# A second layer normalisation moved from VectorE to ScalarE in a GELU and projection stage

**Profiler page.** One profiled execution on the slowest core, in us unless ns is written; L12 is line 12 of the kernel. 1 busy time (PEld: TensorE's weight loads), 2 busy tenths in 40 slices (PEclk: granted clock), 3 DMA queues, 4 the chain that ended last, 5 costly groups with the idle time before them and its releaser, 6 DMA issues. The chain is left out here.

```text
span 6673.1 us, 102974 instructions
## 1 busy us (share of the span) xinstructions
PE 3088.7 (46%) x32420; PEld 2698.7 (40%) x32421; DVE 4560.0 (68%) x9184; ACT 2108.5 (32%) x3521; POOL 2010.8 (30%) x1654
## 2 busy tenths in 40 slices
PE   4622001110023433666666666664999763266500
PEld 3522001110023333566666666663666652255500
DVE  7687999888267777777777777776444557622266
ACT  4643001110000000555555555553544331122200
POOL 3032000000745000555555555550000017600076
PEclk8855555555555555666666666666999885599955
DMA  3000000000158988111111111121000001266522
GB/s 108 0 4 25 0 0 0 0 0 13 49 173 295 312 303 284 35 36 36 36 36 36 36 36 35 36 34 27 0 0 0 11 30 51 67 174 174 158 74 72
DMA packets 325889, 465.96 MB, mean 70 GB/s; under 512 B 50799, under 2 KB 253861, under 8 KB 304820
## 3 DMA queue, kind: packets, MB, share of 16 engines
q1 hardware_dynamic: 139972, 280.29, 13.0%
q0 software_dynamic: 62192, 110.85, 6.7%
q10 hardware_dynamic: 123648, 73.94, 3.6%
HBM read 354.47 MB, written 107.16 MB: 69 GB/s over the span
## 5 line engine op out<-in xcount | busy, mean ns | idle before, releaser
L1107 POOL DMA_INDIRECT su_got<-unit_rows,su_src x768 | 1069.8, 1393 | 1340.5 <-DVEq L1254 593.8
L1122 PE MATMUL su_ps_t<-ident_b,su_hot 128*128 128x128 bf16 x6144 | 733.1, 308 | 599.4 <-DVE su_hot L1213 504.4
L1122 PEld LDWEIGHTS su_ps_t<-ident_b,su_hot 128*128 128x128 bf16 x6144 | 625.6, 163 | 680.3 <-issue 512.3
L1174 ACT ACTIVATE su_turned<-su_ps_t 128x1024 bf16<-128x1024 bf16 x768 | 740.7, 1016 | 59.7 <-PE su_ps_t L1122 59.7
L996 PE MATMUL ro_ps<-parts,ro_hot 128*128 x5120 | 289.7, 234 | 449.8 <-DVE ro_hot L1023 449.8
L1213 DVE TENSOR_TENSOR su_hot<-su_places,su_local 128x2048 bf16<-128x2048 bf16 x384 | 470.4, 1225 | 38.0
L648 PE MATMUL so_ps<-const,so_keys 128*128 128x128 f32 x448 | 78.9, 358 | 883.8 <-DVEq L611 775.2
L996 PEld LDWEIGHTS ro_ps<-parts,ro_hot 128*128 128x128 bf16 x5120 | 264.9, 127 | 474.7 <-issue 473.7
L739 POOL DMA_INDIRECT fi_probe<-sorted_keys,fi_chunk_idx x129 | 122.3, 948 | 1075.1 <-DVEq L824 1034.3
L648 PEld LDWEIGHTS so_ps<-const,so_keys 128*128 128x128 f32 x448 | 75.3, 192 | 887.2 <-DVEq L611 776.8
L2516 POOL DMA_INDIRECT cl_got<-expert_results,place x256 | 257.0, 1004 | 577.8 <-PEq L2472 500.1
(11 more groups left out here) (426 smaller groups left out, 7451.2 us busy)
## 6 DMA issues: line engine op xcount, KB each, us to landing
ro_lows<-src_low SPq DMA_DIRECT2D x160, 1024.0 KB
unit_rows<-ro_rows ACTq DMA_DIRECT2D x160, 336.0 KB, 6.2
ce_w<-in_fpack SPq DMA_DIRECT2D x144, 321.0 KB, 3.1
ce_x<-expert_rows SPq DMA_DIRECT2D x144, 128.0 KB, 2.2
expert_results<-ce_out ACTq DMA_DIRECT2D x144, 128.0 KB, 2.2
su_got<-unit_rows,su_src POOLq DMA_INDIRECT x768
out_x<-cl_z SPq DMA_DIRECT2D x32, 256.0 KB, 2.2
expert_rows<-R,place POOLq DMA_INDIRECT x256, 2.2
```

The lines of the kernel that those rows point to most:

```text
L1107: pool.indirect_dma_start(got[u][:, t, :, :].rearrange("e k c -> e (k c)"), None, D["rows"], bass.IndirectOffsetOnAxis(ap=src[u][:, t:t + ...
L1122: ins = pe.transpose(ps_t[t % 2][:, r, :], hot[u][:, :, t * RUN + r], K.ident_b[:, :])
L1174: act.activation(turned[:, t * RUN:(t + 1) * RUN, :], ps_t[t % 2][:, :, :], ACT.Copy).then_inc(t_used, 1)
```

**Starting point.**

| what | value |
| --- | --- |
| median of three runs | 6676.9 us (6669.25 to 6677.03) |
| profiled execution | 6675.31 us |
| its span | 6673.1 us |
| busy, TensorE matmul | 3088.7 us (46%) |
| busy, VectorE | 4560.0 us (68%) |
| busy, ScalarE | 2108.5 us (32%) |
| busy, GpSimd | 2010.8 us (30%) |
| steps of `gp_y` on VectorE, first and last start | 358.9 and 630.8 us |

**Task.**

```python
# end of the first graph layer
mu = jnp.mean(h_prime, axis=-1, keepdims=True)
var = jnp.mean(jnp.square(h_prime - mu), axis=-1, keepdims=True)
hn = (h_prime - mu) / jnp.sqrt(var + EPS) * gamma + beta
return jax.nn.gelu(hn, approximate=False)
...
# residual, second normalisation (without gamma and beta), projection
x = x + _L0_gnn_ref(_layernorm(x, axis=-1), adj, ...)
x = x + _L0_ffn_ref(_layernorm(x, axis=-1), ...)
...
h = (x_flat @ W_gat).reshape(M, HEADS, NUM_EXPERTS)   # first line of _L0_ffn_ref
```

**Modification.** ScalarE makes `y` as Identity(scale * x + bias), four activations in each turn, with the reciprocal deviation as scale and a per-row bias; VectorE makes only that bias, `shift` = -mean * reciprocal deviation, in one operation on 128x4. VectorE's four `tensor_scalar` into `y` are left out. ScalarE's new activations stand behind its GELU in the turn. The normalisation into `pre` and GpSimd's passes stay as they are.

```diff
--- before.py
+++ after.py
@@ -331,12 +331,12 @@
 
         stats, mv, std = sb("stats", [P, 2 * U, 6]), pair("mv", [P, 2 * U, 2]), pair("std", [P, 2 * U])
         pre, post = pair("pre", [P, U, F]), pair("post", [P, U, F])
-        y, yT = sb("y", [P, U, F]), sb("yT", [P, U, P])
+        y, yT, shift = sb("y", [P, U, F]), sb("yT", [P, U, P]), sb("shift", [P, U])
         ps_T = ctx.enter_context(nc.psum_tensor("gp_ps_T", [P, U, P], F32))
         ps_o = ctx.enter_context(nc.psum_tensor("gp_ps_o", [P, U, ROW + HEADS], F32))
-        (loaded, zero_ready, zeroed, stats_done, std_ready, pre_normal, pre_ready, post_ready, y_ready, yT_done, yT_ready,
+        (loaded, zero_ready, zeroed, stats_done, std_ready, pre_normal, pre_ready, post_ready, shift_ready, y_ready, yT_done, yT_ready,
          proj_done) = [
-            sem(n) for n in ("loaded", "zero_ready", "zeroed", "stats_done", "std_ready", "pre_normal", "pre_ready", "post_ready", "y_ready",
+            sem(n) for n in ("loaded", "zero_ready", "zeroed", "stats_done", "std_ready", "pre_normal", "pre_ready", "post_ready", "shift_ready", "y_ready",
                              "yT_done", "yT_ready", "proj_done")]
         block = ctx.enter_context(nc.Block())
         DEPTH = 5
@@ -398,6 +398,12 @@
                 if alive(it - 2):
                     act.wait_ge(pre_ready, it - 1)
                     act.activation(post[k][:, :, :], pre[k][:, :, :], ACT.Gelu).then_inc(post_ready, 1)
+                if alive(it - 4):
+                    act.wait_ge(shift_ready, it - 3)
+                    for u in range(U):
+                        ins = act.activation(y[:, u, :], cast_col(K.X, U * (it - 4) + u), ACT.Identity,
+                                             bias=shift[:, u:u + 1], scale=std[1 - k][:, U + u:U + u + 1])
+                    ins.then_inc(y_ready, 1)
 
             turns(turn, act)
 
@@ -442,8 +448,10 @@
                     normalise(pre[1 - k], K.Y, U * (it - 1), m[:, 0:U], r[:, 0:U])
                     dve.drain().then_inc(pre_normal, 1)
                 if alive(it - 4):
-                    normalise(y, K.X, U * (it - 4), m[:, U:2 * U], r[:, U:2 * U])
-                    dve.drain().then_inc(y_ready, 1)
+                    at_least(dve, y_ready, it - 4)
+                    dve.scalar_tensor_tensor(out=shift[:, :], in0=m[:, U:2 * U, 0], scalar=-1.0, in1=r[:, U:2 * U],
+                                             op0=ALU.mult, op1=ALU.mult)
+                    dve.drain().then_inc(shift_ready, 1)
 
             turns(turn, dve)
             dve.drain()
```

**Estimate beforehand.** VectorE was taken as the stage's limit at 9.04 us a turn; a four-engine loop of 7.7, about 7.9, would replace it. Saving 1.14 us in 27 turns, 31, less draining losses, nets 28: 6649 us, range 6632 to 6668.

**Effect.** Run time stayed within half a per cent, up by 0.23%.

The kernel became slower: 6684.0 us (median of 9 runs, 6680.64 to 6696.59) against 6672.29 us for the kernel before in its 9 runs, a ratio of 1.0023 (95% interval 1.0012 to 1.0033), so 8 to 22 us. The profiled execution took 6682.58 us.

What follows compares the result with a forecast made beforehand.

Steps and rivals of the forecast that it cites:

- what it saves should reach the end: The GELU and projection stage runs from about 340 to 635 us behind barriers, so its saving should reach the kernel's end.
- the saving in the stage: GELU and projection stage: 1.14 us saved in each of 27 turns, 31 us; net 28 us after the draining turns.
- The form of the loop: In the changed stage y starts after VectorE's shift and precedes the transposes, making a loop through four engines, 7.7 us.
- transposes to VectorE's copy: Loop term in a turn: from the transposes to VectorE's copy of the projection, 3.85 us.
- copy to the end of the normalisation into pre: Loop term in a turn: from VectorE's copy to the end of the first normalisation, 1.62 us.
- from there to the end of shift: Loop term in a turn: VectorE's shift and drain, put at 0.35 us.
- four activations on ScalarE: Loop term in a turn: four 128x128 activations, 386 ns each in the attention stage, so 1.54 us.
- handovers: Loop term in a turn of the changed stage: handovers, put at 0.3 us.
- ScalarE had room: In the changed stage ScalarE's work was to rise from 4.04 to 5.6 us a turn, which fits.
- the rival that was named for a slower end: Identity needs its own ScalarE table: two more 1.28 us loads a turn, about 9.6 us, 6692 in all; slower chance 0.05.
- VectorE's remaining work: In the changed stage, some 6.4 us a turn, hidden under the loop even if GpSimd slows its statistics somewhat.
- The three draining turns: The changed stage's turns without GpSimd were to lose about 1 us each.

**Why the prediction was wrong.**

**The main cause of the slower time lies outside the stage of the change.** The change takes 28 instructions out of VectorE's program, and the loop of a later stage, the first experts stage, comes to stand where its branch back takes 274 ns and not 191. Those 0.08 us stand ahead of the statistics on which ScalarE's square root, its table load and at last TensorE wait, so TensorE's idle gap in every second step grows from 1.79 to 1.88 us. Behind 11 of the 15 gaps the granted clock, the share of TensorE's full clock that the chip gives, then fell to half for a moment; in the kernel before it fell behind none. The stage took 601 us and not 582. With the change in place and 28 empty drains, instructions that compute nothing, put into VectorE's program where it waits for a load, the stage took 582 us again and the whole 6669.96 us, 0.9993 of the kernel before. With the change not in place and 100 such drains, the stage took 600 us and the whole 6695.51 us, 1.0028. With the code where it was and only the gap made longer, to 1.99 us, by three drains inside that loop, the stage took 604 us and the whole 1.0019. So the place of the code acts through the length of the gap.

**Two steps of the prediction failed. The first is "what it saves should reach the end".** The prediction took the later stages as fixed, since barriers part them, and its sum had no term for them; the first experts stage lost 19 us. A barrier parts data, but the engine's program is one piece, and this stage's clock turned on a tenth of a microsecond.

**The second is the saving in the stage: 28 us were forecast, 3.9 measured (295.2 to 291.3 us).** For the forecast itself this is the larger of the two. With the code's place restored the kernel took 6669.96 us, still above the range of 6632 to 6668 us; with shift made earlier in the turn, which mended the saving, it took 6639.63 us, inside the range, though the experts stage was still slow. The clock made a small gain into a loss, and the mis-sized saving had left only a small gain. The form of the loop was right: TensorE's transposes, ScalarE's copy, the projection, VectorE, ScalarE's activations, and back to the transposes. Its terms in the turn that begins at 481.61 us of the trace after:

| term | forecast us | measured us |
| --- | --- | --- |
| transposes to VectorE's copy | 3.85 | 3.86 |
| copy to the end of the normalisation into pre | 1.62 | 1.63 |
| from there to the end of shift | 0.35 | 1.38 |
| four activations on ScalarE | 1.54 | 1.65 |
| handovers | 0.3 | 0.21 |
| sum | 7.66 | 8.73 |

The mean turn beside GpSimd took 8.8 us where 7.9 were forecast. The shift, VectorE's one new operation, is the term that failed: it took 1.03 us more than the prediction gave it. The prediction had read that VectorE's instructions beside GpSimd's passes are long, and then put a new one in just that place, at the price of a free VectorE. Held by GpSimd it took 1.27 us; in the same kernel's draining turns, without GpSimd, 0.16. It starts within 0.01 us of GpSimd's pass and ends with it. The Trainium skill says in "SBUF — State Buffer", section "Who interferes with whom", that a VectorE instruction with two inputs in SBUF contends with a GpSimd instruction that reads SBUF, and that whoever is second waits for the whole of the other; the trace agrees, by these two numbers. With shift made ahead of the normalisation into pre, it took 0.16 us in every turn, the turn fell from 8.8 to 7.2 us on average, the stage to 245.2 us and the whole kernel to 6639.63 us, 0.9945 of the kernel before, though the experts stage still took 598 us there. So the hold by GpSimd and the wait behind the normalisation together had cost the idea 46 us; no run parts the two.

**What was right.** ScalarE had room: 135.49 us busy of 208 after the change. Identity needed no table load of its own (ScalarE made 65 in the stage before and after), so the rival that was named for a slower end did not come about; the kernel became slower by a way that was not on the list. VectorE's remaining work, 139.93 us of the 208 or 6.1 us a turn, did hide under the loop. The three draining turns lost 1.5, 0.7 and 0.7 us (6.89, 6.15 and 6.14 against 5.42 each), 2.9 in all, where about 3 was forecast.

**What stays open.** Why the branch takes 191 ns in one place and 274 or 288 in another was not sought; the runs show that it follows the place of VectorE's code. A gap made longer by drains was run at 1.99 us, not at the 1.88 us of the change. The falls of the clock are counted in one execution of each kernel; the medians of the others go the same way. Other stages moved with the code too, and in both directions: the stage that sums the messages took 1894 to 1895 us from its first instruction to its last in the three traces with VectorE's code at the old place there, and 1899 to 1901 us in the three with it moved, while the graph layer behind the first experts stage and the last stage took together 589 to 590 us at the old place and 584 to 585 us when moved. The two all but cancel, and neither was tested by itself. In the stage of the change the branch back took 289 ns before and 191 after, 13 times, so up to 1.3 us of the 3.9 saved there may be the place's and not the idea's.

**What to carry to other kernels.**

When a change makes an engine's program longer or shorter, compare the later stages too, stage by stage with the granted clock beside the time; a difference in a stage that was not touched can be tested by empty instructions, put where the engine waits anyway, that restore the old length. A stage in which TensorE has a recurring gap and just keeps its higher clock is worth a look by itself, as a tenth of a microsecond more in the gap cost 3% of the stage's time here. And a small instruction is not cheap if it starts with GpSimd's pass: put what the next engine waits for ahead of whatever lets GpSimd start.

**What the runs showed of the hardware that was not expected.**

- A taken branch back on VectorE cost 191 ns to the next instruction in one place of the code, 274 and 288 in two others, in one and the same loop of 98 executed instructions. The Trainium skill gives about 108 ns for compare-and-branch in "Advanced Engine Details and Errata", section "Control Flow Timing"; from the start of the taken branch to the next instruction it was longer in every one of these places, and the measurement decides; in the last round, where the branch is not taken, it was 97 ns.
- TensorE's granted clock fell behind 9 to 12 of the 15 gaps of 1.88 to 2.02 us in each of four traces, and behind none of the 15 gaps of 1.79 to 1.82 us in each of the two others, in a stage where TensorE is busy 91% of the time. Each fall cost about 1.6 us: the 19 us that the stage lost, less 15 times 0.08 for the longer gap, over 11 falls. The Trainium skill tells in "TensorE: Matmul & The Clock Gate", section "HAM oscillation — how this bites in real kernels", of a loop in which a recurring wait brings the clock down again in each round; the trace agrees that the fall recurs, with 11 falls in 15 rounds, but the waits told of there are longer than the gaps of 1.88 us here.
- Of VectorE and GpSimd, whichever started first held the other. With shift made first, one addition of 128x512 on VectorE began 0.35 us behind the start of GpSimd's pass and took 1.46 us, the pass 1.26; the same addition 6.7 us later began 0.03 us ahead of the pass and took 0.66 us, and the pass 1.75.
